# Expert tiles among the attention steps, and PSUM banks in rings of 512 columns

### What does this kernel compute?

```python
def attn(x):                                   # 16 query heads, 4 key heads, 8 features a head
    q, k = rope(rms_norm(x @ w_q)), rope(rms_norm(x @ w_k))
    scores = tanh(q k^T / sqrt(8) / 50) * 50
    return softmax(causal(scores)) @ (x @ w_v) @ w_o

def ffn(x):                                    # 16 heads, no mask
    hn = layernorm(x, ln1_g, ln1_b)
    x = x + softmax(q k^T / sqrt(8)) @ v @ wo + bo      # q, k, v from hn
    hn2 = layernorm(x, ln2_g, ln2_b)
    idx = argmax(hn2 @ gate_w + gate_b)                 # one of 8 experts for each token
    y = relu(hn2 @ w1[e] + b1[e]) @ w2[e] + b2[e]       # 128 -> 512 -> 128, e = idx
    return x + y

x = layernorm(x + attn(x)); x = layernorm(x + ffn(x))
```

### What was edited?

1. A plan is made four times: when batches 7, 11, 14 and 15 have been ranked. Each but the last hands out full tiles of 128 rows alone (9, 8 and 6 slots), and moves each expert's front `fr` past the rows that were taken; the last hands out the other 17 slots with the remainders.
2. The steps of a tile (`g_row`, `g_w`, `g_hT`, `g_hTc`, `g_up`, `g_mid`, `g_down`, `g_z`, `g_res`, `g_rs`, `g_y`, `g_out`) stand in the one order of steps beside those of the batches. The loop behind the batches is gone. The order is a new table with a rank for every step and batch or tile.
3. PSUM: `scores1`, `scores2`, `peaks` and `prep` become rings of 512 columns: 2 banks for `b` and for the tiles, 2 for `e`, 1 for the maxima, 1 for the transposes and projections. Each user claims the next bank of its ring when its last reader has read it. Score, tanh and second exp steps have 512 columns instead of 1024 and are twice as many (12 for 6, 16 for 8 in a batch); the first exp stays at 1024.
4. The 8 writes of padding rows go over three queues: 3 from SyncE, 3 from ScalarE, 2 from GpSimd.

```diff
+RINGS = {'b': 2, 'e': 2, 'm': 1, 'p': 1}
+RING_OF = dict(a="p", b="b", d_mx="m", d="p", e="e", p="p", g="b")
+PLANS = [(7, 0, 9), (11, 9, 17), (14, 17, 23), (15, 23, SLOTS)]
+ORDER = {
...
+    "b_sc0": (24, 67, 148, 251, 440, 527, 801, 898, 1108, 1217, 1385, 1556, 1643, 1854, 2031, 2185),
...
+    "f_place": (449, 645, 778, 966, 1131, 1308, 1496, 1707, 1880, 2117, 2238, 2436, 2615, 2739, 2836, 2921),
+    "f_scatter": (455, 657, 780, 975, 1137, 1315, 1508, 1735, 1916, 2127, 2247, 2438, 2620, 2741, 2841, 2927),
+    "p_plan": (1721, 2439, 2839, 2923),
...
+    "g_down": (1835, 1845, 2023, 2272, 2278, 2339, 2346, 2389, 2393, 2504, 2517, 2562, 2577, 2617, 2626, 2648, 2668,
+        2891, 2896, 2929, 2935, 2948, 2952, 2978, 2981, 3008, 3010, 3027, 3030, 3056, 3061, 3068, 3089, 3095, 3101,
+        3119, 3122, 3143, 3147, 3152),
...
-        scores1 = psum("scores1", [P, 1024])
-        scores2 = psum("scores2", [P, 1024])
-        peaks = psum("peaks", [P, 512])
-        prep = psum("prep", [P, 512])
+        ring = {k: [psum(f"ring_{k}{j}", [P, 512]) for j in range(count)] for k, count in RINGS.items()}
...
+        turns = {k: [step for step in order if step[0] in READER and ring_of(step[0]) == k] for k in RINGS}
+        turn = {step: j for k in RINGS for j, step in enumerate(turns[k])}
+
+        def bank(name, n):
+            k = ring_of(name)
+            return ring[k][turn[name, n] % RINGS[k]]
...
-            for s in range(SLOTS + 4):
-                if s < SLOTS:
-                    load_rows(s)
-                if s >= 4:
-                    load_weights(s - 4)
...
+            def claim(name, n):
+                k = ring_of(name)
+                before = turn[name, n] - RINGS[k]
+                if before >= 0:
+                    user, at = turns[k][before]
+                    wait(pe, READER[user][0], at, READER[user][1])
...
-            def b_sc(n, u):
...
-                    pe.wait_ge(b_s.sem, b_s.upto(n, f"tanh{u - 1}"))
...
-                for j in range(2):
-                    i = 2 * half + j
...
-                    mm = nc.tensor.matmul(scores1[:, j * 512:(j + 1) * 512],
...
+            def b_sc(n, w):
...
+                claim(f"b_sc{w}", n)
+                u, j = w // 2, w % 2
...
+                nc.tensor.matmul(bank(f"b_sc{w}", n)[:], kT1[32 * i:32 * i + 32, n % 2, keys * P:(keys + 1) * P], rows,
+                                 start=True, stop=True).then_inc(b_t.sem, 1)
...
+            def g_hT(s):
+                wait_turn(pe, tile_in[s % 8], s, 8, 16)
+                claim("g_hT", s)
+                nc.tensor.transpose(bank("g_hT", s)[:, 0:P], t_row[:, s % 8, 0:D], eye).then_inc(hT_t.sem, 1)
+
+            def g_up(s):
+                pe.wait_ge(hT_s.sem, hT_s.upto(s, "x"))
+                wait_turn(pe, w_in[s % 4], s, 4, 16)
+                claim("g_up", s)
+                for c in range(FC):
+                    mm = nc.tensor.matmul(bank("g_up", s)[:, c * P:(c + 1) * P], w_up[:, s % 4, c * P:(c + 1) * P],
+                                          t_hT[:, s % 2, :], start=True, stop=True)
+                mm.then_inc(up_t.sem, 1)
+
+            def g_down(s):
+                e = pe.value_load(slots[0:1, 0, s:s + 1], min_val=0, max_val=E - 1)
+                pe.wait_ge(relu_s.sem, relu_s.upto(s, "x"))
+                claim("g_down", s)
...
-                nc.scalar.activation(p1[:, u], scores1[:], ACT.Tanh, scale=float(ISQ / CAP)).then_inc(b_s.sem, 1)
+                nc.scalar.activation(p1[:, u, j * 512:(j + 1) * 512], bank(f"b_sc{w}", n)[:], ACT.Tanh,
+                                     scale=float(ISQ / CAP)).then_inc(b_s.sem, 1)
...
-                nc.scalar.activation(p2[:, u], scores2[:], ACT.Exp, scale=float(ISQ)).then_inc(e_s.sem, 1)
+                nc.scalar.activation(p2[:, u, j * 512:(j + 1) * 512], bank(f"e_sc{w}", n)[:], ACT.Exp,
+                                     scale=float(ISQ)).then_inc(e_s.sem, 1)
...
+            def q_act(n):
+                act.wait_ge(r_v.sem, r_v.upto(LAST, "pad"))
+                for e in range(3, 6):
+                    at = act.value_load(padpos[0:1, e:e + 1], min_val=0, max_val=E * REGION - P)
+                    act.dma_start(routed[bass.ds(at, P), :], padrow[:, :]).then_inc(pads_out[1], 16)
...
+            def p_plan(n):
+                k = [last for last, *_ in PLANS].index(n)
+                last, lo, hi = PLANS[k]
+                c, final = hi - lo, k == LAST
...
+                nc.vector.tensor_tensor(cnt[:], rows, fr[:, 0:E], ALU.subtract).then_inc(r_v.sem, 1)
...
+                nc.vector.tensor_tensor(full[:], over(cnt[:], TOK // P),
+                                        const["steps" if final else "ends"].rearrange("p (e k) -> p e k", e=E),
+                                        ALU.is_gt).then_inc(r_v.sem, 1)
...
+                    nc.vector.tensor_tensor(fr[:, 0:E], fr[:, 0:E], took[:], ALU.add).then_inc(r_v.sem, 1)
```

More of the change, by code:

```diff
@@ L35 @@
 ROW = 264
-NCONST = dict(revexp=2 * E, base=E, ids=4, part=1, steps=E * (TOK // P), upto=E * E, slot=SLOTS * E,
+NCONST = dict(revexp=2 * E, base=E, ids=4, part=1, steps=E * (TOK // P), ends=E * (TOK // P), upto=E * E, slot=SLOTS * E,
               slotrow=SLOTS, half=HA)
@@ L59, in constants @@
         steps=rows(np.tile(np.arange(TOK // P) * P, (E, 1))),
+        ends=rows(np.tile(np.arange(TOK // P) * P + P - 1, (E, 1))),
         upto=rows(e[None, :] <= e[:, None]),
@@ L82, in upto, with __init__ @@
         return n * len(self.names) + self.names.index(name) + 1
+class PlanSteps:
+    def __init__(self, sem, names, after, before):
+        self.sem = sem
+        self.names = [names.split() + after.split() for _ in PLANS[:-1]] + [before.split() + names.split()]
+    def upto(self, k, name):
+        return sum(len(names) for names in self.names[:k]) + self.names[k].index(name) + 1
 def wait(eng, steps, n, name):
@@ L157 @@
[L157 to L161, removed]
+RINGS = {'b': 2, 'e': 2, 'm': 1, 'p': 1}
+RING_OF = dict(a="p", b="b", d_mx="m", d="p", e="e", p="p", g="b")
+PLANS = [(7, 0, 9), (11, 9, 17), (14, 17, 23), (15, 23, SLOTS)]
+LAST = len(PLANS) - 1
+ONLY = dict(p_bT=(0,), p_bTc=(0,), p_plan=tuple(last for last, *_ in PLANS), q_sp=(B - 1,), q_act=(B - 1,), q_pool=(B - 1,))
@@ L164, in batch_order, with ring_of, plan_of @@
+def ring_of(name):
+    return RING_OF.get(name[:4]) or RING_OF[name[0]]
+def plan_of(s):
+    return next(k for k, (_, lo, hi) in enumerate(PLANS) if lo <= s < hi)
 def batch_order():
-    steps = [(BATCH_AT[n] + at[PART[n]], name, n) for name, *at in SEQ for n in range(B)]
+    steps = [(rank, name, n) for name, ranks in ORDER.items()
+             for n, rank in zip(ONLY.get(name, range(len(ranks))), ranks)]
     return [(name, n) for _, name, n in sorted(steps)]
@@ L277, in post_ln_block @@
         pos = sb("pos", [P, 2, T], I32)
+        fr = sb("fr", [P, E + 1])
+        fdiff = sb("fdiff", [P, E])
+        given = sb("given", [P, E + 1])
+        taken = sb("taken", [P, E])
+        took = sb("took", [P, E])
+        leap = sb("leap", [P, E])
+        slotc = sb("slotc", [P, SLOTS])
+        slotf = sb("slotf", [P, SLOTS])
         cnt = sb("cnt", [P, E])
@@ L322, in post_ln_block @@
         rows_out = [sem(f"rows_out{j}") for j in range(2)]
-        s_v = steps("s_v", "identh base tail ids pad padcol")
+        s_v = steps("s_v", "identh base tail ids pad padcol fr frend given")
         s_p = steps("s_p", "v1 v2 k2 v1a v1b v2a v2b ms")
@@ L332, in post_ln_block @@
         a_p = steps("a_p", "rms stack")
-        b_t = steps("b_t", "sc0 sc1 sc2 sc3 sc4 sc5")
-        b_s = steps("b_s", "tanh0 exp0 tanh1 exp1 tanh2 exp2 tanh3 exp3 tanh4 exp4 tanh5 exp5")
+        b_t = steps("b_t", " ".join(f"sc{j}" for j in range(12)))
+        b_s = steps("b_s", " ".join(f"tanh{j}" for j in range(12)))
+        b_x = steps("b_x", "exp0 exp1 exp2 exp3 exp4 exp5")
         b_p = steps("b_p", "mask0 mask1 mask2 mask3 mask4 mask5")
@@ L347, in post_ln_block @@
         d_w = steps("d_w", "qT kT")
-        n_v = steps("n_v", "nm")
         d_p = steps("d_p", "stack")
         m_t = steps("m_t", MAXES)
-        m_v = steps("m_v", MAXES)
-        e_t = steps("e_t", " ".join(f"sc{j}" for j in range(8)))
-        e_s = steps("e_s", " ".join(f"exp{j}" for j in range(8)))
+        m_v = steps("m_v", MAXES + " nm")
+        e_t = steps("e_t", " ".join(f"sc{j}" for j in range(16)))
+        e_s = steps("e_s", " ".join(f"exp{j}" for j in range(16)))
         f_t = steps("f_t", "pv0 pv1 pv2 pv3 ob oT y hT gate rank")
@@ L357, in post_ln_block @@
         f_p = steps("f_p", "rstd sum id")
-        r_v = steps("r_v", "padf pad cnt full ntile below csum jump passed e pjump r row e7 es")
-        pads_out = sem("pads_out")
+        r_v = PlanSteps(sem("r_v"), "dist fdiff full ntile below jump csum leap passed pjump e r e7 first es row", "given taken took fr", "padf pad")
+        pads_out = [sem(f"pads_out{j}") for j in range(3)]
```

(153 more changed lines are left out.)

362 lines of the change are left out of this document (193 added, 169 removed), and 143 rows, old and new, of tables (ORDER, SEQ).

### What does the profiler show before the change?

The page is one execution under the profiler, slowest core; times in us unless marked ns, Lnnn a source line. Parts: engine busy times, 40 slices in busy tenths (PEclk is TensorE's granted clock), DMA queues, the critical chain, the costliest instruction groups (busy, mean ns, idle before and its releaser), DMA issues.

```text
span 804.6 us, 15029 instructions
## 1 busy us (share of the span) xinstructions
PE 604.7 (75%) x5065; PEld 324.2 (40%) x5065; DVE 493.8 (61%) x1397; ACT 433.4 (54%) x650; POOL 460.3 (57%) x492
## 2 busy tenths in 40 slices
PE   1355668988888889988888898888778550787883
PEld 0133324343443434434344353443433230676773
DVE  1235566587778887778788788666655322344443
ACT  1566265565758667576775866754314310455552
POOL 4576664566667586766776566460311115377775
PEclk9977756688798887889879878787566565899997
DMA  6201000000000000000000000000000002555660
GB/s 159 78 1 62 7 0 8 1 8 2 22 8 15 8 15 23 14 8 23 1 21 15 8 15 2 16 15 1 15 0 15 14 14 94 158 169 173 176 186 18
DMA packets 27324, 31.94 MB, mean 40 GB/s; under 512 B 6970, under 2 KB 18912, under 8 KB 27248
## 3 DMA queue, kind: packets, MB, share of 16 engines
q1 hardware_dynamic: 22896, 22.29, 9.8%
q0 software_dynamic: 3200, 7.51, 2.6%
q10 hardware_dynamic: 1152, 1.17, 0.5%
HBM read 22.24 MB, written 9.11 MB: 39 GB/s over the span
## 4 chain that ended last, share of the span: by engine, by line
PE 46%; issue 18%; DVE 16%; POOL 12%; ACT 4%; SPq 1%; DMA 1%; POOLq 1%; ACTq 0%; DVEq 0%
PE out L675 8%; PE peaks L639 7%; DVE mx L995 6%; PE scores L740 4%; PE scores L661 3%; POOL rs L1148 3%; PE out L749 3%; PE prep L611 3%; POOL stack L1151 2%; PE out L559 2%; PE scores L546 2%; POOL p L1167 2%; PE out L583 2%; PE prep L618 2%; PE prep L510 2%
## 5 line engine op out<-in xcount | busy, mean ns | idle before, releaser
L995 DVE TENSOR_REDUCE mx<-peaks 128x2 f32<-128x512 f32 x256 | 176.2, 688 | 97.2 <-PE peaks L639 94.4
L801 ACT ACTIVATE p<-scores 128x1024 f32<-128x1024 f32 x128 | 131.0, 1023 | 58.0 <-PE scores L661 57.4
L639 PE MATMUL peaks<-kc,qs 32*128 32x256 f16 x512 | 119.0, 319 | 41.1 <-DVE mx L995 38.0
L1167 POOL TENSOR_SCALAR_AFFINE_SELECT p<-p 128x512 f32<-128x512 f32 (+1 forms) x96 | 77.9, 824 | 89.3 <-ACT p L774 89.0
L770 ACT ACTIVATE p<-scores 128x1024 f32<-128x1024 f32 x96 | 98.0, 1021 | 47.2 <-PE scores L546 46.1
L1148 POOL TENSOR_TENSOR rs<-ms,small 128x40 f32<-128x40 f32 x16 | 108.3, 6768 | 21.6 <-DVE ms L887 21.4
L774 ACT ACTIVATE p<-p 128x1024 f32<-128x1024 f32 x96 | 101.6, 1058 | 1.7
L675 PE MATMUL out<-p,v 128*32 128x256 f32 x1024 | 96.7, 514 | 0.0
L1151 POOL TENSOR_SCALAR stack<-stack 128x256 f16<-128x256 f16 (+1 forms) x96 | 65.8, 706 | 42.0 <-DVE stack L980 39.4
L661 PE MATMUL scores<-qs,kc 32*128 32x256 f16 x512 | 69.8, 337 | 19.2 <-ACT p L801 15.3
L639 PEld LDWEIGHTS peaks<-kc,qs 32*128 32x128 f16 x512 | 30.7, 98 | 118.1 <-DVE mx L995 96.5
(11 more groups left out here) (137 smaller groups left out, 1068.9 us busy)
## 6 DMA issues: line engine op xcount, KB each, us to landing
w_up<-in_L_ffn_w SPq DMA_DIRECT2D x40, 256.0 KB
t_row<-routed_rows SPq DMA_DIRECT2D x40, 132.0 KB, 2.1
xs<-in_L_attn_x SPq DMA_DIRECT2D x16, 128.0 KB, 2.3
routed_rows<-padrow SPq DMA_DIRECT2D x8, 132.0 KB, 1.9
qs<-mT SPq DMA_DIRECT2D x64, 2.0 KB
out<-t_y,t_idx POOLq DMA_INDIRECT x40
b_down<-in_L_ffn_b SPq DMA_DIRECT2D x1, 512.0 KB, 5.1
routed_rows<-row,pos POOLq DMA_INDIRECT x32
```

The lines of the kernel that those rows point to most:

```text
L639: mm = nc.tensor.matmul(peaks[:, g * S:(g + 1) * S], qs2[32 * i:32 * i + 32, n % 2, 2 * k + g, t * P:(t + 1) * P], kc2[32 * i:32 * i + 32, ...
L801: nc.scalar.activation(p2[:, u], scores2[:], ACT.Exp, scale=float(ISQ)).then_inc(e_s.sem, 1)
L995: nc.vector.tensor_reduce(mx2[:, t, i, 2 * k:2 * k + 2], peaks[:].rearrange("p (g s) -> p g s", g=2), X, ALU.max).then_inc(m_v.sem, 1)
L1167: nc.gpsimd.affine_select(out=w, in_=w, compare_op=ALU.is_ge, fill=0.0, base=0, pattern=[[0, w.shape[1]], [1, P]], channel_multiplier=-1). ...
```

### What were the times without the change?

| | |
|---|---|
| time, median of 3 runs | 806.39 us (804.78 to 809.24) |
| the profiled execution: its time, its span | 806.41 us, 804.6 us |
| busy: TensorE, VectorE, GpSimd, ScalarE | 604.7, 493.8, 460.3, 433.4 us |
| share of TensorE in the chain of work that ended last | 46% |
| granted clock of TensorE, mean | 0.795 |

### What happened to the run time?

Change in run time: +3.1%.

| | before | after |
|---|---|---|
| median, in one comparison of 10 runs each | 808.84 us | 836.28 us (823.37 to 844.42) |
| ratio of the times | | 1.031, 95% interval 1.025 to 1.037 |
| the profiled execution: time, span | 806.41, 804.6 us | 825.91, 824.0 us |
| granted clock of TensorE, mean | 0.795 | 0.772 |

What follows compares the result with a forecast made beforehand. Two stages were taken to set the time: attention to about 663 us, then 40 expert tiles alone. Moved tiles -67 +27, pad rows -8, clock -8, rings -8 gave -64: 742 us, 8 in 10 between 708 and 778.

Steps and rivals of the forecast that it cites:

- The strongest way to slower: Each engine's one fixed order: a tile step ahead of its operands stalls all behind it; 845 us; slower given 0.07.
- Tiles among attention steps: 23 of 40 expert tiles move from the end: -67 us; half of their 53 us of TensorE work added: +27.
- The price of 2.94 us for a moved tile: Time per expert tile in the loop at the end; 23 moved tiles were to take 67 us from it.
- Pad rows over three queues: Padding writes from 666.36 us spread over three queues, with third-plan tiles filling the gap to 687 us: -8 us.
- Rings of 512 columns: TensorE fills one bank while ScalarE reads the other; each split adds about 0.27 us of ScalarE; net -8 us.
- the slack that was counted on: ScalarE's added split time, 14 splits a batch at about 0.27 us, falls in slack that mostly exists.
- A denser drain at a higher clock: Tiles among the last draining batches lift TensorE's granted clock somewhat from 0.59, against 0.94 among the tiles: -8 us.

### Why was the prediction wrong?

**The main cause.** The change is slower because its one table of ranks also puts the attention steps in a new order, and that order takes 38.7 us a batch instead of 32.0. With the new order of the attention steps alone, tiles still at the end, the kernel took 881.6 us; with the old order and all else the same, 804.5 us. These 77 us are more than all that the tiles give back: the split of the score steps gave 3 us, the order cost 77, and the 23 moved tiles, with the rings, the four plans and the pad rows, gave back 45. Putting the old order back into the changed kernel did not make it faster (857.0 us): a batch then took 33 us until the first tile steps came, but those, placed by a simple rule, left TensorE up to 9.4 us at rows that had not landed.

**The step that failed.** The sum took the old attention as it stood, 663 us, and added and subtracted tile work, pad rows, clock and rings. It had no term for a new order of the attention steps, though the diff replaced the whole table. The strongest way to slower named the fixed order of each engine, but as a danger of the 23 moved tiles; the slow pace is there without them. Of its 845 us the bulk was counted for tile work and ScalarE's splits, and neither was it; that it lies near the measured 836.3 is luck.

**Tiles among attention steps: the sum came out right, by two errors that cancel.** Against the kernel with the new order and all tiles at the end (881.6 us), the changed kernel with 23 tiles moved takes 836.3 us: 45 us less. The forecast for tiles and pad rows was -67 + 27 - 8 = -48 us. In the profiles the last batch is ranked at 739.1 us instead of 731.9, so the tiles' TensorE work cost 7 us among the attention steps and not 27; and what follows is 84.9 us instead of 145.2, 60 us less, where 67 + 8 was forecast. The price of 2.94 us for a moved tile was too high: it spreads over 40 tiles the 16.6 us from the last tile's first up-matmul to the end, which stay however many tiles are left. From tile to tile the kernel before takes 2.58 us (first up-matmuls from 687.2 to 788.0 us, 39 intervals), so 23 tiles are worth 59 us. In the changed kernel the last 17 follow each other at 3.2 us (757.9 to 809.4 us).

**Pad rows over three queues: little of it came.** Behind the last ranking the first rows of a tile reach TensorE after 17.7 us, for 18.4 before. SyncE now writes three pads itself, with the tile loads behind them in its queue. The first up-matmul comes 5.7 us sooner (18.7 us for 24.4): before, it stood 4.5 us for weights that were loaded behind the rows.

**Rings of 512 columns: the sign was right, the size about half.** With the halves split alone the kernel took 804.5 us, 0.6% less (interval 0.1 to 1.0%), 3 us where -8 was forecast. A split adds 0.18 us of ScalarE, 2 x 600 - 1023 ns, and not 0.27; that the time did not rise agrees with the slack that was counted on.

**A denser drain at a higher clock: right.** From 600 to 640 us the granted clock was 0.81 for 0.59. Whether that was worth the 8 us of the sum, no run shows. In mid-stage it went the other way, which the sum did not have: 0.78 for 0.85 from 360 to 480 us.

**What in the order costs it.** The maxima of a batch's second attention are made in 16 turns on one PSUM bank: TensorE fills it, VectorE's reduction of 0.69 us reads it, TensorE fills it again. In the traces these turns take 32.0 us a batch with the new order and 24.9 with the old, and what lies between two batches' turns stays at about 8 us. That the two add up to the pace is so by definition; where the added 7.1 us stand is read from the records. 6.0 of them are the bank waiting, its reduction done, for TensorE's next matmuls (11.2 us a batch for 5.2), and TensorE is busy with other steps in 11.0 of these 11.2 us; 0.8 are VectorE starting later (3.5 us for 2.7). The new order puts 52 of the 64 value-sum matmuls of the first attention between turns, where the old one has none, and 14 times 32 matmuls of the second attention in one piece. Such a block took 3.64 us at half the clock and 1.93 us at the full clock, and one reduction covers 0.69 us of it.

One move in the old order tests this alone: with all value sums of the second attention in blocks of 32, the kernel took 838.6 us, 34 us more, and of the 2.4 us by which the turns grew 2.1 are the bank waiting for TensorE. It makes 31 blocks, though, where the new order has 14. Two more moves say less than they seem to: with half or all of the first attention's value sums between turns the kernel took 919.3 and 973.4 us, but the steps that depend on them moved along on all four engines, and the larger part of what the turns gained (5.6 of 9.3 us, 8.3 of 15.5) is VectorE starting its reductions late, in part held at steps whose operands came late, with ready work behind them. So it is shown that the new order costs the time, and that in the turns the loss stands where the bank waits for a busy TensorE; how the 77 us divide among its moves is open, for all four engines got a new order and none was changed alone.

The share of the clock is open too. It was 0.74 and 0.77 in the two stretches of 120 us from 240 to 480 us with the new order alone, for 0.84 and 0.86 with the old, and no run held it fixed while the order changed. An estimate from executions of one kernel, the one with the halves split alone (797.7 us at a mean clock of 0.811, 809.1 us at 0.793), would put the new order's mean clock of 0.75, for 0.80, at some 30 of the 77 us; which of the two, the longer waits or the lower clock, brings the other, it does not tell.

**The overlap of two row groups was a wrong lead.** After the result the busy time of the score steps (100.0 and 74.4 us for 69.8 and 52.7) looked like the cause. With their matmuls side by side again these fell to 72.5 and 53.4 us, and the kernel took 883.7 us, slower by 47; the split in the old order, which also spreads them, was slightly faster. By the Trainium skill, TensorEngine Tiling (Array Packing), Key Properties, different tiles of the array can execute their matmuls in parallel; the traces here do not tell, for the starts of a pair are 3 ns apart in the old score step, but also only 7 ns apart with the two loops of that step exchanged, when the pair shares one row group. With that exchange the ratio was 0.999 (0.995 to 1.002).

### What carries over to other kernels?

When a diff replaces a schedule, time the new order of the old work by itself before counting what the moved work gives. Look for a resource with one buffer that every batch passes through in turns: in this kernel, work of TensorE between two turns was covered only up to the 0.69 us that the other side takes, so spread such work in pieces of that size and put large blocks where the turns rest. Price a loop's tile from tile to tile, and its run-out once. A busy share near 90% did not say here that an engine's work was the limit; the same 5065 matmuls were busy for 603 to 704 us, by the order and grouping of the steps.

### What was not expected of the hardware?

The busy time of TensorE in the records is not a measure of its work: same matmuls, 604.7 us in the kernel before and 703.9 us in the slowest run, as they spread out and the granted clock fell from 0.795 to 0.699. In the clock records of these traces the clock is granted either in full or by half, so a stretch's mean tells how long it had each, and the same block of 32 matmuls took 1.93 or 3.64 us by it. And a small move spread to other engines: with two value-sum steps of ten batches placed behind the first and second turn, and the steps that depend on them moved along, the kernel took 115 us more, and over half of what the turns gained was VectorE starting its reductions late.
